# Strips of a graph kernel turned whole into two pairs of banks, narrower logits and messages, and other places for the first strips and rows

**Profiler page.** The page is one execution under the profiler, slowest core; times in us unless marked ns, Lnnn a source line. Parts: engine busy times, 40 slices in busy tenths (PEclk is TensorE's granted clock), DMA queues, the critical chain, the costliest instruction groups (busy, mean ns, idle before and its releaser), DMA issues.

```text
span 2073.9 us, 26081 instructions
## 1 busy us (share of the span) xinstructions
PE 1927.6 (93%) x9544; PEld 756.9 (36%) x9544; DVE 1100.9 (53%) x1981; ACT 851.6 (41%) x1144; POOL 481.4 (23%) x1416
## 2 busy tenths in 40 slices
PE   5768999999999999999999999999999999999998
PEld 3323433334333333333333334333343334433332
DVE  6657544674456644565445654466544674455302
ACT  5852455135551355423553245523455135550000
POOL 2541233013330133202332123311233112330000
PEclk7988999999999999999999999999999999999999
DMA  7983788868889588795888958887788868877000
GB/s 204 292 251 112 242 290 260 330 218 275 274 275 368 163 289 273 253 396 165 285 271 275 362 188 280 274 309 277 235 289 257 331 220 277 264 237 321 14 1 10
DMA packets 387376, 513.74 MB, mean 248 GB/s; under 512 B 49330, under 2 KB 311474, under 8 KB 372914
## 3 DMA queue, kind: packets, MB, share of 16 engines
q1 hardware_dynamic: 352930, 394.50, 59.0%
q10 hardware_dynamic: 34320, 117.59, 14.2%
HBM read 390.40 MB, written 121.63 MB: 247 GB/s over the span
## 4 chain that ended last, share of the span: by engine, by line
PE 80%; DVE 10%; ACT 4%; issue 3%; DMA 2%; POOL 1%; SPq 0%; ACTq 0%; DVEq 0%; POOLq 0%
PE pacc L744 49%; PE strip L656 10%; PE kacc L685 10%; PE logits L672 3%; PE strip L715 3%; PE pacc L722 2%; ACT col L436 2%; ACT nat L426 1%; DMA nat<-in_adj 1%; PE pacc L694 1%; DVE tmp L510 1%; DVE small L511 1%; DVE small L508 1%; DMA col<-in_adj 1%; DVE stat L509 1%
## 5 line engine op out<-in xcount | busy, mean ns | idle before, releaser
L744 PE MATMUL pacc<-aT,stat 128*64 128x512 f32 x4096 | 961.4, 602 | 14.8 <-DVE stat L522 14.8
L551 DVE TENSOR_TENSOR nat<-nat,col 128x1024 f32<-128x1024 f32 x224 | 274.7, 1226 | 416.6 <-ACT col L436 416.6
L744 PEld LDWEIGHTS pacc<-aT,stat 128*64 128x64 f32 x4096 | 270.0, 137 | 519.7 <-issue 501.7
L558 DVE SCALAR_TENSOR_TENSOR nat<-nat,logits 128x1024 f32<-128x1024 f32 x240 | 293.1, 1221 | 200.3 <-ACT logits L445 199.3
L436 ACT ACTIVATE col<-strip 128x1024 f32<-128x1024 f32 x224 | 228.4, 1020 | 335.7 <-PE strip L656 335.7
L445 ACT ACTIVATE logits<-logits 128x1024 f32<-128x1024 f32 x240 | 242.1, 1009 | 267.1 <-PE logits L672 263.6
L379 POOL TENSOR_TENSOR tiny<-kdeg 128x1 f32<-128x1 f32 x128 | 29.8, 233 | 1266.8 <-DVE nat L558 1266.8
L656 PE MATMUL strip<-ident,col 128*128 128x128 f32 x2048 | 285.5, 283 | 28.3 <-ACT aT L436 22.0
L426 ACT ACTIVATE nat<-nat 128x1024 f32<-128x1024 f32 x256 | 268.7, 1050 | 68.0 <-DVE coef L533 53.1
L656 PEld LDWEIGHTS strip<-ident,col 128*128 128x128 f32 x2048 | 224.5, 143 | 171.5 <-issue 132.4
L685 PE MATMUL kacc<-nat,xs 128*64 128x512 f32 x1024 | 254.7, 619 | 11.0 <-POOL xs L395 11.0
(11 more groups left out here) (92 smaller groups left out, 1130.5 us busy)
## 6 DMA issues: line engine op xcount, KB each, us to landing
col<-in_adj SPq DMA_DIRECT2D x256, 512.0 KB, 5.7
nat<-in_adj SPq DMA_DIRECT2D x256, 512.0 KB, 5.8
turned_adj<-col ACTq DMA_DIRECT2D x224, 512.0 KB, 6.3
aT<-turned_adj SPq DMA_DIRECT2D x56, 2048.0 KB, 12.6
xb<-in_x SPq DMA_DIRECT2D x8, 512.0 KB, 8.6
out<-xb SPq DMA_DIRECT2D x16, 256.0 KB, 7.5
aT<-in_L_gnn_U ACTq DMA_DIRECT2D x1, 128.0 KB, 5.7
aT<-in_L_gnn_Wm SPq DMA_DIRECT2D x6, 16.0 KB
```

Source lines behind the costliest of these rows:

```text
L551: nc.vector.tensor_tensor(rows, rows, turned_rows, ALU.add).then_inc(sum_ready, 1)
L558: nc.vector.scalar_tensor_tensor(rows, rows, 1.0, sim_bank(k, u)[:, :], ALU.mult, ALU.mult, accum_out=kdeg[:, u // 2, u % 2:u % 2 + 1]).th ...
L744: mm = nc.tensor.matmul(pacc[g][e * C:(e + 1) * C, :], rows[:, t, :], tiles_of(aT[:, t, g * PAIR:(g + 1) * PAIR], e), start=(first and t = ...
```

**Old kernel.**

| what | value |
| --- | --- |
| median of three executions | 2072.93 us |
| profiled execution: own time, span | 2075.74 us, 2073.9 us |
| mean granted clock of TensorE | 0.972 |
| busy: TensorE, VectorE, ScalarE, GpSimd | 1927.6, 1100.9, 851.6, 481.4 us |
| transposes of units (L656), 2048 | 285.5 us busy |
| messages (L715, 48 of them, 384 instructions) | 59.2 us busy |
| self terms (L722, 48 of them, 96 instructions) | 50.4 us busy |
| logits (L672), into both banks, 256 units | 102.0 us busy |
| transfers in slices 1 to 4 of 40 (51.8 us each) | 204, 292, 251, 112 GB/s |

**Reference program.**

```python
def block(x, A, U, w, layers):            # one batch; ln is the layer norm, d a column of degrees
    h = relu(ln(x))
    K = 0.5 * (A + A.T) * sigmoid(U @ U.T)
    d = rsqrt(K.sum(1))
    x = x + w * (K * d[:, None] * d[None, :]) @ h              # K product
    h = relu(ln(x))
    x = x + (A + I) @ h / (A.sum(1) + 1)                       # MEAN
    h = relu(ln(x))
    for Wm, Ws, b in layers:                                   # CONV0, CONV1, CONV2; relu after two
        h = A @ (h @ Wm.T) + h @ Ws.T + b
    x = x + h
    h = relu(ln(x))
    return x + A @ h / max(A.sum(1), 1)                        # MESSAGES
```

**Patch.** Each strip's two units are turned one right behind the other, each into a pair of banks of its own (three pairs in the head, two later), and a unit's logits go into the pair that held its turned columns. Logits, messages and self terms become pairs of products of 64 columns of weights, logits with zeros in the lower half of the operands. Messages and turned hidden rows use the product's own banks. The first two strips of the next but one batch stand in MESSAGES; in the head, rows of the first 26 units are loaded into tiles three further on. Not shown: the transfer order that follows from this, and the set-up of the U factors.

```diff
+TILES_AHEAD = NAT // 2
-HEAD_LAG, BODY_LAG = 3, 2
+HEAD_LAG = 4
...
+    MEAN: [("fold", 0, 11), ("rows", 0, 12), ("norm", 0, 12), ("fold", 1, 15), ("strip", 0, 15), ("rows", 1, 15),
+           ("turn", 0, 15), ("product", 2, 15), ("msg", 0, 15), ("logits", 0, 15), ("self", 0, 15), ("norm", 1, 15),
+           ("vector", 0, 15), ("turn", 1, 18), ("msg", 1, 19), ("product", 1, 19), ("self", 1, 19)],
...
-UNIT_AT = [1, 4, 7, 9, 17, 20] + [22 + n // 2 * 3 + n % 2 for n in range(26)]
...
+STRIP_AT = [-8, -1, 8, 15, 21, 25, 28, 32, 36, 39, 43, 46, 50, 54, 57, 61]
+SECOND_STRIP_AT = [-1, 5, 15, 20, 23, 27, 30, 33, 37, 40, 43, 47, 50, 54, 57, 61]
+IN_FOLLOW, SECOND_IN_FOLLOW = 3, 2
+XNORM_AT, SECOND_XNORM_AT = (-13, 28), (2, 28)
+LAST_KPROD_AT = 67
+COEF_AT = 67
+K_FOLD_AT, K_ROWS_AT, K_NORM_AT = 68, 69, (69, 78)
...
+    head = [("sums", 0, 0), ("turned", 0, 0), ("sums", 0, 1), ("turned", 0, 1), ("uturn",)]
     for u in range(UNITS):
+        if u > 1:
+            head += [("sums", 0, u), ("turned", 0, u)]
+        if u > 0:
+            head += [("add", 0, u - 1), ("sim", 0, u - 1), ("mult", 0, u - 1)]
+        if u == 2:
+            head.append(("xnorm", 0, 0))
...
+    head += [("add", 0, UNITS - 1), ("sim", 0, UNITS - 1), ("mult", 0, UNITS - 1), ("coef", 0)]
+    head += [("kprod", 0, i) for i in range(STRIPS) if 2 * i + 1 + HEAD_LAG > UNITS - 1]
+    head += [(name, 0, K_PRODUCT, g) for name in ("fold", "rows", "norm") for g in range(2)]
...
+            for i, at in enumerate(STRIP_AT if b else SECOND_STRIP_AT):
+                behind[first + at - 1] += both("sums", k, i)
+                if i != follows:
+                    behind[first + at] += both("turned", k, i)
+                    behind[first + at + 2] += both("add", k, i) + both("sim", k, i) + both("mult", k, i)
+                if i and i - 1 not in (follows - 2, follows - 1):
+                    behind[first + at + 3].append(("kprod", k, i - 1))
...
+    def pair_of(k, u):
+        return u % (2 if k else 3)
...
+    IN_TILES = UNITS - NAT
+
+    def in_tile(k, u):
+        return k == 0 and u < IN_TILES
...
-        logits = pb("logits", PAIR)
-        strip = pb("strip", PAIR)
+        units = [pb(f"unit{g}", PAIR) for g in range(2)]
         kacc = [pb(f"kacc{g}", CHUNK) for g in range(2)]
         pacc2 = pb("pacc", PAIR)
+        units.append(pacc2)
...
+        def rows_of(k, u):
+            if in_tile(k, u):
+                return aT[:, u // 2 + TILES_AHEAD, u % 2 * PAIR:(u % 2 + 1) * PAIR]
+            return nat[:, nat_slot(k, u), :]
+
+        def unit_pair(k, u):
+            return units[pair_of(k, u)]
...
                     if k == 0:
                         to = aT[:, u // 2, (u % 2) * PAIR:(u % 2 + 1) * PAIR]
+                        if u // 2 >= TILES_AHEAD:
+                            act.wait_ge(k_used, u // 2 - TILES_AHEAD + 1)
...
+                if held[0] == "sim":
+                    pe.wait_ge(k_ready, held[1] * UNITS + held[2] + 1)
...
-                    if k:
-                        pe.wait_ge(k_ready, n)
-                    elif u >= 2:
-                        pe.wait_ge(k_ready, n - 1)
+                    pe.wait_ge(turned_ready, n + 1)
                     i, h = u // 2, u % 2
-                    for e in range(2):
-                        o = h * PAIR + e * CHUNK
-                        mm = nc.tensor.matmul(sim_bank(k, u)[:, e * CHUNK:(e + 1) * CHUNK],
-                                              uT[e * C:(e + 1) * C, 0, i * P:(i + 1) * P],
-                                              uT[e * C:(e + 1) * C, 1, o:o + CHUNK], start=True, stop=True)
+                    for c in range(2):
+                        o = h * PAIR + c * CHUNK
+                        for e in range(2):
+                            mm = nc.tensor.matmul(unit_pair(k, u)[e * C:(e + 1) * C, c * CHUNK:(c + 1) * CHUNK],
+                                                  uT[:, 0, i * P + e * C:i * P + (e + 1) * C], uT[:, 1, o:o + CHUNK],
+                                                  start=True, stop=True)
...
-                        mm = nc.tensor.matmul(bank[:, j * P:(j + 1) * P], hT[:, g, j * P:(j + 1) * P],
-                                              wT[:, 2 * (p - CONV0), :], start=True, stop=True)
+                        for e in range(2):
+                            o = j * P + e * C
+                            mm = nc.tensor.matmul(pacc[g][e * C:(e + 1) * C, j * P:(j + 1) * P], hT[:, g, o:o + C],
+                                                  wT[:, 2 * (p - CONV0), :], start=True, stop=True)
...
-                    pair_free(b, p, g)
-                    pe.wait_ge(hT_ready, hT_n[made(b, p, g)])
-                    nc.tensor.matmul(pacc[g][:, :], wT[:, 2 * (p - CONV0) + 1, :], hT[:, g, :],
-                                     start=True, stop=False, skip_group_check=True)
+                    pe.wait_ge(stat_ready, msg_n["msg", b, p, g])
+                    for e in range(2):
+                        nc.tensor.matmul(pacc[g][e * C:(e + 1) * C, :],
+                                         wT[:, 2 * (p - CONV0) + 1, e * C:(e + 1) * C], hT[:, g, :],
+                                         start=True, stop=False, skip_group_check=True)
```

More of the change, by code:

```diff
@@ L42 @@
     CONV2: [("fold", 0, 11), ("rows", 0, 12), ("norm", 0, 12), ("fold", 1, 15), ("rows", 1, 16), ("norm", 1, 16)],
-    MESSAGES: [("fold", 0, 13), ("rows", 0, 14), ("fold", 1, 15), ("rows", 1, 17)],
+    MESSAGES: [("fold", 0, 13), ("rows", 0, 14), ("fold", 1, 15), ("rows", 1, 16)],
 }
-UNIT_AT = [1, 4, 7, 9, 17, 20] + [22 + n // 2 * 3 + n % 2 for n in range(26)]
[L48 to L52, removed]
+STRIP_AT = [-8, -1, 8, 15, 21, 25, 28, 32, 36, 39, 43, 46, 50, 54, 57, 61]
@@ L62, in schedule @@
         if u == 9:
-            steps.append(("weights",))
+            head += [("weights",), ("xnorm", 0, 1)]
         done = u - 1 - HEAD_LAG
         if done >= 0 and done % 2 == 0:
[L66 to L71, removed]
@@ L73, in schedule @@
-    behind = [[] for _ in range(SPAN * batches + GROUPS)]
+            head.append(("kprod", 0, done // 2))
+    head += [("add", 0, UNITS - 1), ("sim", 0, UNITS - 1), ("mult", 0, UNITS - 1), ("coef", 0)]
+    head += [("kprod", 0, i) for i in range(STRIPS) if 2 * i + 1 + HEAD_LAG > UNITS - 1]
+    head += [(name, 0, K_PRODUCT, g) for name in ("fold", "rows", "norm") for g in range(2)]
+    behind = {n: [] for n in range(-GROUPS, SPAN * batches + GROUPS)}
     for b in range(batches):
@@ L76, in schedule @@
         k = b + 1
[L77 to L91, removed]
+        follows = SECOND_IN_FOLLOW if b == 0 else IN_FOLLOW
@@ L92, in schedule @@
         for p, follow in FOLLOW.items():
             for name, g, at in follow:
[L94 to L98, removed]
-        if k < batches:
-            behind[first + SPAN + 1].append(("coef", k))
+                to = behind[first + GROUPS * p + at]
@@ new lines, in schedule @@
+                if name in ("strip", "logits", "vector", "product"):
+                    if k < batches:
+                        to += {"strip": both("turned", k, follows), "logits": both("sim", k, follows),
+                               "vector": both("add", k, follows) + both("mult", k, follows),
+                               "product": [("kprod", k, follows - g)]}[name]
+                else:
+                    to.append((name, b, p + 1 if name in ("msg", "self") else p, g))
+        if k < batches:
+            for g in range(2):
+                behind[first + (XNORM_AT if b else SECOND_XNORM_AT)[g]].append(("xnorm", k, g))
+            for i, at in enumerate(STRIP_AT if b else SECOND_STRIP_AT):
[5 more added lines that the diff above has]
+                    behind[first + at + 3].append(("kprod", k, i - 1))
+            behind[first + LAST_KPROD_AT].append(("kprod", k, STRIPS - 1))
+            behind[first + COEF_AT].append(("coef", k))
+            for g in range(2):
+                behind[first + K_FOLD_AT].append(("fold", k, K_PRODUCT, g))
+                behind[first + K_ROWS_AT].append(("rows", k, K_PRODUCT, g))
+            for g in range(2):
+                behind[first + K_NORM_AT[g]].append(("norm", k, K_PRODUCT, g))
@@ L101, in schedule @@
+    steps = head + [s for n in range(-GROUPS, 0) for s in behind[n]]
     for b in range(batches):
@@ L105, in schedule @@
                 steps += behind[SPAN * b + GROUPS * p + n]
-    for late in behind[SPAN * batches:]:
-        steps += late
-    return steps
+    return steps + [s for n in range(SPAN * batches, SPAN * batches + GROUPS) for s in behind[n]]
 def transfers(batches):
-    order = [("x", 0)]
+    order = []
     for u in range(UNITS):
         order += [("col", 0, u), ("nat", 0, u)]
+        if u == 1:
+            order.append(("x", 0))
         if 4 <= u < 10:
             order.append(("weight", 0, u - 4))
[L119 to L137, removed]
-            order += fills + outs
+    for k in range(1, batches + 1):
```

(148 more changed lines are left out.)

44 lines of the change are left out of this document (21 added, 23 removed).

**Predicted.** TensorE was taken to bound the seven middle batches, transfers and VectorE chains the head. Terms -30 -10 -10 -22 +13 -19 -15 -5 = -98 us, with perhaps 10 back for new waits, gave 1985 us, range 1945 to 2035.

**Outcome.** New time over old: 0.9582, so faster.

The kernel takes 1985.6 us (median of four executions, 1984.84 to 1986.69) against 2072.57 us before: a ratio of 0.9582, 95% interval 0.9565 to 0.9598, so 87 us less. The profiled execution has a span of 1983.5 us against 2073.9, 90.4 us less, and the mean granted clock of TensorE is 0.98 against 0.972.

A forecast was written before the change was run, and what follows sets the result against it.

The forecast's parts named there:

- a price near 0.1 us for a change: TensorE's products beside transposes or logits: each change of shape was taken to cost near 0.1 us.
- 22 us for turning a strip in one run: TensorE's transposes: sixteen in one run halve the shape changes, 112 strips x 0.2 us (estimate), 22 us saved.
- The term for logits, +13 net: Four half-width products on all rows: +25 us over 224 units, 12 counted back because no shape changes behind them.
- Messages and self terms: TensorE's work on messages and self terms: about 0.2 us less each, 96 of them, 19 us saved.
- The waits of messages for turned strips: Message products waiting for ScalarE's copy out of two shared banks: all 29.9 us recovered by using the product's own bank.
- logits for VectorE: Logits waiting behind VectorE: 10 of 24.8 us recovered, since VectorE's multiply still releases the two pairs.
- the layernorm waits ahead of MESSAGES: Starting the next batch's strips in MESSAGES should fill another 10 us of layernorm waits.
- the last term, 10 us for new waits: New waits at the tightly spaced strips give perhaps 10 us of the gain back.
- the 20 expected: Head: 15 us from rows loaded into later tiles, 5 from coefficients ahead of the folds and later norms.
- Rows loaded into later tiles: Head, 20 to 60 us: transfers at 178 GB/s against 292 later miss 4.6 MB; recovering it saves 15 us.
- The forecast's strongest way to a slower kernel: Each of 112 strips waits 1.2 us before the next transposes: 134 us lost against 98, about 2109 us; slower 0.08.

**Why the time was forecast well, and which terms were not.**

The forecast was 1985 us and the time is 1985.6, but that is luck: two errors of some 30 us cancelled. It expected 28 us from TensorE's work and 60 us from its waits. The traces show the reverse: busy time fell by 58.3 us (1927.6 to 1869.3), idle time by 32.1. (The forecast also took the seven batches before as 247.5 us each; they last 249.4 on average, and no term of its sum rests on that.)

The main cause of the 87 us is that TensorE changes less often between products of 64 columns of weights and other shapes. In the seven batches behind the head (batch 0's own K product, before the first MEAN), 53.8 of the 71.5 us saved are busy time at a nearly equal clock (0.98 and 0.99), and the same 5360 matmuls with the turned matrix and for the K product take 55.8 us less. The forecast had a price near 0.1 us for a change and 22 us for turning a strip in one run; this term was too small. Turning the second unit of only 12 of 16 strips a group later costs 27.6 us, 0.33 us each time; for all 112 strips that would be 37 us (estimate). With the terms for logits and messages as measured below, that makes about 38 of the 58.3 us of work. The rest is read from the traces alone, where products beside logits and messages take 1.71 us a group instead of up to 1.87; no run takes this part back by itself. The Trainium skill, "TensorEngine Tiling (Array Packing)", section Key Properties, says that a change of tiling mode, as against a change of tile, drains TensorE. The traces fit that: a group takes 1.71 us between products of 64 columns and took 1.87 between transposes and wide logits before.

The term for logits, +13 net, was right. Narrow logits cost 0.43 us per unit where the wide ones cost 0.31, and with the wide ones put back the kernel takes 6.2 us less, 13.6 less in the seven batches. Once strips are turned whole, only one run of logits per strip changes the shape, too few to pay for the longer products. Messages and self terms gave about 15 us in the traces, from start to start, of 19 expected.

The waits of messages for turned strips (29.9 us) and of logits for VectorE (24.8) went fully, the second by more than the 10 us expected; the layernorm waits ahead of MESSAGES fell by 13.6. In the kernel before, giving messages and turned hidden rows the product's own banks, and nothing else, saves 22.3 us. In its profile 20.0 us of idle time are gone, as 13.1 us of waits of self terms come with it, and 4.6 us of busy time. So the rival cause, waits for banks, is a true but smaller part: it leaves the busy time nearly as it was, and in the whole change idle time fell by 32.1 us of 90.4.

The step that failed outright is the last term, 10 us for new waits. Waits for columns of the adjacency matrix that arrive late cost 54.7 us after, 5.4 before: 47.6 us of the 54.7 lies in the batches, in strips that now start while the tiles are being filled. The forecast looked for new waits at the tightly spaced strips; only one of 3.8 us is there. With these columns moved ahead of the last fills, TensorE waits 33.8 us for fills instead, and the time falls by only 13.6 us: in that stretch the DMA engines are always busy (share 1.01 to 1.03, 374 to 410 GB/s), so one order trades one wait for the other. Further orders were not tried. The Trainium skill, "Trainium Kernel Development and Optimization", section Key Constraints, says that transfers issued from different queues run on the same 16 DMA engines and interleave. The trace fits that: from 380 to 396 us of the kernel after, the queue of loads and fills moved 5.51 MB and that of the stores of turned units 1.05 MB, while the 16 engines were busy throughout (share 1.02 to 1.04).

The head gave 17.5 us of the 20 expected, with parts that were off. Rows loaded into later tiles, with the K product one unit later, are worth 33.7 us of the head, not 15: with the six row buffers and the K product one unit earlier it lasts 173.3 us instead of 139.6, as the transfer queue waits 76.4 us for row buffers in its first 135 us instead of 9.9 for them and 36.7 for column buffers. Thus the head's other changes together cost about 16 us with six row buffers (before: 157.1), and which of them does was not tried.

The forecast's strongest way to a slower kernel, that strips wait for their pairs, is real at other positions: with units turned singly, wide logits and the second unit's logits a group later, the kernel takes 2091.0 us, with 39.6 us of waits for a pair and, in the seven batches, 38.4 of the K product for the degree. At the positions of this change that single wait of 3.8 us is all that the seven batches show of it.

**What to carry to other kernels.**

Order work on TensorE so that products of one shape stand together, and price each change from start to start in the timeline of a quiet stretch: here 0.33 us for each extra run of transposes. A product made narrower to match its neighbours pays only if it removes more changes than it adds time. When waits are taken out of a kernel whose transfers are near their rate in some stretch, expect part of the gain back as waits for those transfers, and look for that stretch before pricing the gain.

**What the runs showed of the hardware.**

Behind a wait of 7.2 us TensorE ran in part at the lower of its two clocks. Around this wait, the longest for columns in the kernel after (from 402.1 to 409.3 us), the granted clock goes from full (2.4 GHz) to a mix of full and half (1.2 GHz), and stays so in the first stretch of work behind it:

```profile
395.00:402.00 7.00, 7.00 (x38) 2.65 (x34) 0.00 (x0) 0.00 (x0) 0.00 (x0) 1.00 1.01 424
402.00:410.00 8.00, 0.82 (x6) 0.73 (x5) 1.23 (x1) 1.02 (x1) 0.00 (x0) 0.82 1.09 332
410.00:418.00 8.00, 8.00 (x36) 3.24 (x36) 1.49 (x2) 2.40 (x3) 0.00 (x0) 0.76 1.00 312
```

A clock of 0.76 over 8 us of work is by estimate 1.9 us lost on top of the 7.2 us of the wait. The batches of the kernel before had such dips too (0.57 from 672 to 680 us, around a wait of 3.5 us for VectorE), and the middle batches' mean clock is 0.99 in both.
